# Graph layers on one core: a bias added by VectorE, and a new order of work in layer 1

**Trace summary.** The page is one execution under the profiler, slowest core; times in us unless marked ns, Lnnn a source line. Parts: engine busy times, 40 slices in busy tenths (PEclk is TensorE's granted clock), DMA queues, the critical chain, the costliest instruction groups (busy, mean ns, idle before and its releaser), DMA issues.

```text
span 5341.6 us, 75723 instructions
## 1 busy us (share of the span) xinstructions
PE 4060.4 (76%) x21631; PEld 2499.0 (47%) x21631; DVE 3893.4 (73%) x4090; ACT 1143.5 (21%) x1912; POOL 1940.5 (36%) x2019
## 2 busy tenths in 40 slices
PE   0677558999966776777762888859999999847777
PEld 0677535555544444444441555523333333346666
DVE  2777737767772777677773777759999999857777
ACT  0111113222322222222320122211111111123333
POOL 1000076444107333333104776336666667400000
PEclk9999966656567888888875666669999999979999
DMA  5544367777645544445423776632222222168886
GB/s 98 105 109 102 85 140 192 188 172 175 160 132 121 150 137 129 130 137 151 133 89 95 212 210 207 198 100 60 60 55 65 55 64 55 41 164 212 208 213 175
DMA packets 1242145, 705.56 MB, mean 132 GB/s; under 512 B 1151465, under 2 KB 1155920, under 8 KB 1241700
## 3 DMA queue, kind: packets, MB, share of 16 engines
q1 hardware_dynamic: 984852, 586.81, 40.1%
q0 software_dynamic: 63568, 72.46, 6.6%
q10 hardware_dynamic: 193536, 44.13, 4.2%
HBM read 432.08 MB, written 279.94 MB: 133 GB/s over the span
## 4 chain that ended last, share of the span: by engine, by line
PE 39%; DVE 31%; issue 15%; DMA 4%; SPq 3%; POOL 3%; ACT 2%; ACTq 2%; DVEq 1%; POOLq 0%
DVE C L2387 9%; PE PS L1199 8%; PE PS L1196 6%; PE PS L1215 6%; PE PS L1212 6%; DVE X L2215 3%; DMA messages_d<-GR 3%; POOL GR L879 2%; PE PS L1235 2%; DVE st L1902 2%; PE PS L1398 2%; ACTq L1607 2%; DVE A L2240 2%; DVE A L2205 2%; DVE A L1953 1%
## 5 line engine op out<-in xcount | busy, mean ns | idle before, releaser
L879 POOL DMA_INDIRECT GR<-h_odd,ix x1176 | 1141.6, 971 | 1254.3 <-issue 690.0
L879 POOL DMA_INDIRECT GR<-h_even,ix x784 | 770.9, 983 | 1311.9 <-DVEq L2175 1075.2
L2387 DVE SCALAR_TENSOR_TENSOR C<-X,relcol,PS 128x896 f32<-128x896 f32 x896 | 962.5, 1142 | 61.7 <-PE PS L1398 29.7
L1398 PE MATMUL PS<-C,WR 128*64 128x512 f32 x3584 | 861.4, 606 | 19.1 <-DVE C L2387 17.4
L2185 DVE TENSOR_TENSOR A<-PS,local 128x512 f32<-128x512 f32 x784 | 528.6, 690 | 374.0 <-PE PS L1199 240.9
L1551 ACT ACTIVATE TT<-PS 128x512 f32<-128x512 f32 x448 | 243.7, 544 | 1240.9 <-PE PS L1199 1050.0
L1902 DVE TENSOR_REDUCE st<-H 128x14 f32<-128x896 f32 x280 | 290.5, 1079 | 270.1 <-ACT H L1435 267.5
L1199 PE MATMUL PS<-A 128*64 128x128 f32 x3136 | 363.4, 347 | 162.9 <-DMA A<-messages_d 85.1
L1398 PEld LDWEIGHTS PS<-C,WR 128*64 128x64 f32 x3584 | 213.0, 136 | 541.3 <-DVE C L2387 395.2
L1065 PE MATMUL PS<-ones,A 128*128 128x1 f32 x1568 | 352.0, 353 | 136.1 <-DVE A L1953 132.6
L1199 PE MATMUL PS<-A,WIN 128*64 128x128 f32 x3136 | 372.1, 354 | 70.7 <-DVE A L2185 58.2
(11 more groups left out here) (272 smaller groups left out, 5666.7 us busy)
## 6 DMA issues: line engine op xcount, KB each, us to landing
x_stream<-X SPq DMA_DIRECT2D x84, 896.0 KB, 3.9
X<-x_stream SPq DMA_DIRECT2D x84, 896.0 KB
h_even<-H SPq DMA_DIRECT2D x56, 896.0 KB, 5.4
messages_d<-GR SPq DMA_DIRECT2D x112, 448.0 KB, 6.7
h_odd<-H SPq DMA_DIRECT2D x56, 896.0 KB, 5.7
H<-h_odd SPq DMA_DIRECT2D x56, 896.0 KB
X<-in_x SPq DMA_DIRECT2D x54, 896.0 KB
A<-messages_d SPq DMA_DIRECT2D x896, 32.0 KB
```

Of the source, the lines that this page charges most:

```text
L879: pool.indirect_dma_start(G[s][:, j * D:(j + 1) * D], None, SOURCE[phase], bass.IndirectOffsetOnAxis(ap=ix[s][:, j:j + 1], axis=0)).then_i ...
L1398: ins = nc.tensor.matmul(to[half * D:(half + 1) * D, :], weights, mask[:, lo:lo + SPLIT], start=r == 0, stop=r == RP - 1 + side)
L2387: v.scalar_tensor_tensor(out=to, in0=kinds, scalar=relcol[:, r:r + 1], in1=(TPS, TPD)[side][:, 0:CW], op0=ALU.is_equal, op1=ALU.mult).then ...
```

**Timings so far.**

| what | value |
|---|---|
| median of three runs | 5349.64 us |
| profiled execution, its time | 5343.4 us |
| its span | 5341.6 us |
| TensorE busy | 4060.4 us (76%) |
| VectorE busy | 3893.4 us (73%) |
| GpSimd busy | 1940.5 us (36%) |
| ScalarE busy | 1143.5 us (21%) |
| chain that ended last | PE 39%, DVE 31%, issue 15%, DMA 4% |

**Task.**

```python
h = relu(layernorm(x)); x = x + L0(h)   # h @ W, sums over edges scaled by degree, + b, then a bounded length
h = relu(layernorm(x)); x = x + L1(h)   # relu(h[src] + edge_attr @ We + be) summed; relu(z @ W1 + b1) @ W2 + b2; leaky relu; layernorm * gamma + beta
h = relu(layernorm(x)); x = x + L2(h)   # mean of h[src] over edges, @ W.T + b
h = relu(layernorm(x)); x = x + L3(h)   # attention over 16 relations
# the scaled layers: out = segment_sum(msgs, dst); L0 adds b to it; L2 gives (msg_sum / max(deg, 1)) @ W.T + b
```

**Patch.** In layers 0 and 2 the bias product and all that prepared it go; VectorE adds the bias after it has scaled the block. In layer 0 the node's own rows are turned with a transpose instead of an identity product. In layer 1 all 28 row loads come from SyncE, the rows are stored one block later, the second norm of a block runs one block later on VectorE, and TensorE's and ScalarE's items stand in a new order.

```diff
-                nc.tensor.matmul(RES[:, lo:lo + width], ET[at:at + NI, (s % 2) * P:(s % 2 + 1) * P],
-                                 bias_rows[at:at + NI, lo:lo + width], start=True, stop=False)
                 for c in range(lo, lo + width, P):
-                    ins = nc.tensor.matmul(RES[:, c:c + P], TT[:, c:c + P], (bdL2 if n else bd0)[:, :], start=False, stop=c + P == lo + width)
+                    ins = nc.tensor.matmul(RES[:, c:c + P], TT[:, c:c + P], (bdL2 if n else bd0)[:, :], start=True, stop=True)
...
                     step(v.tensor_tensor(rows(hidden_rows(s)), rows(RES), spread(nodes(rdeg if n else dinv, b), NI), ALU.mult))
                     dve.sem_inc(op_taken.sem, 1)
+                    u = hidden_rows(s)
+                    step(v.tensor_tensor(rows(u), rows(u), SIDE[:, 384:448].unsqueeze(1).broadcast_to([P, NI, D]), ALU.add))
+                    if n == 0:
+                        dve.sem_inc(u_made.sem, 1)
...
-                        nc.tensor.matmul(to, H[s][:, lo:lo + P], (ident if n == 0 else ident_eps)[:, 0:P], start=True, stop=False)
+                        if n == 0:
+                            nc.tensor.matmul(to, H[s][:, lo:lo + P], ident[:, :], start=True, stop=False, is_transpose=True)
+                        else:
+                            nc.tensor.matmul(to, H[s][:, lo:lo + P], ident_eps[:, 0:P], start=True, stop=False)
...
-                    for g in SP_GROUPS:
+                    for g in range(GROUPS) if n == 1 else SP_GROUPS:
...
-                after = {2: ((hidden, 0),), 3: ((product, 0),), 4: ((hidden, 1),), 5: ((product, 1),),
-                         6: ((hidden, 2), (product, 2), (hidden, 3), (product, 3))}
+                after = {2: ((hidden, 0),), 3: ((product, 0),), 4: ((hidden, 1),), 5: ((product, 1), (hidden, 2)),
+                         6: ((product, 2), (hidden, 3), (product, 3))}
...
-                    (square, root), (square2, root2) = norm_parts(1), norm_parts(1, 2)
-                    return [(attribute_tiles, 0, 0), t[0], h[0], t[1], square, r[0], h[1], root, first, t[2], r[1], h[2], second, t[3], square2,
-                            r[2], h[3], root2, r[3], third, (message_tiles, 0, 0)]
+                    square, root = norm_parts(1)
+                    square2, (root2, _, _) = norm_parts(1, 2)
+                    root2 = root2, AHEAD + 2, 0
+                    return [(attribute_tiles, 0, 0), t[0], h[0], root2, t[1], r[0], square, h[1], root, t[2], r[1], h[2], t[3], r[2],
+                            h[3], r[3], square2, (message_tiles, 0, 0)]
...
-                    return [o[0], o[1], (bend, late, 1), o[2], u_sum, o[3], u_center, o[4], var, o[5], (normed, late, 5), x_sum, o[6],
-                            x_center, (second_variance, late, VARIANCE_STEPS), (second_give, late, 2)]
+                    x_sum, x_center = ((part, late + 1, steps) for part, _, steps in (x_sum, x_center))
+                    return [o[0], x_sum, o[1], x_center, (bend, late, 1), o[2], u_sum, (second_variance, late + 1, VARIANCE_STEPS), o[3],
+                            u_center, (second_give, late + 1, 2), o[4], var, o[5], (normed, late, 2), (shifted, late, 2), o[6],
+                            (joined, late, 1)]
```

More of the change, by code:

```diff
@@ L269, in gnn_kernel @@
         eps1 = sb("eps1", [P, 1])
-        bias2 = sb("bias2", [D, D])
+        bias2 = GB[1][:, 512:640]
         lneps = sb("lneps", [P, 1])
@@ L315, in gnn_kernel @@
         MADE = {1: [OP[0], TP[0]], 3: OP[0:3]}
-        deg_turned_t, bias_rows = hm_off[0:D, :], HT[0:D, 0:W]
         BR0, BR2, BRL2 = (brows[:, P * i:P * (i + 1)] for i in range(3))
@@ L417, in gnn_kernel @@
         rows_turned = sem("rows_turned")
[L418 to L421, removed]
+        u_made = signal("u_made", {"node0": 4})
         search_in = sem("search_in")
@@ L613, in _ @@
             weight(bdM[0:R, :], REmb)
-            weight(bias2[0:32, :], b0.unsqueeze(0).broadcast_to([32, D]))
-            weight(bias2[32:64, :], bL2.unsqueeze(0).broadcast_to([32, D]))
+            for a, frm in ((0, b0), (D, bL2)):
+                weight(bias2[:, a:a + D], frm.unsqueeze(0).broadcast_to([P, D]))
             weight(gam[:, :], gamma.unsqueeze(0).broadcast_to([P, D]))
@@ L763, in windows @@
                             sp.dma_start(WIN[s % 2][:, lo:lo + D], msg_d[bass.ds(at[w], P), :]).then_inc(win_in[s % 2][g].sem, 16)
-                last = 2 if n == 1 else 1
+                last = 2 if n < 2 else 1
                 def together():
                     rotate(sp, [(e, -1, 0) for e in tiles] + [(keep_edges, 1, 0), (rows_of(node), AHEAD - 1, 0), (windows, AHEAD - 1, 0),
-                                                              (store(node), AHEAD + (2 if n == 0 else 1), 0)])
+                                                              (store(node), AHEAD + last, 0)])
                 def apart():
@@ L775, in apart @@
                     scatters_landed(edge)
-                    rotate(sp, [(load(node), 0, 0), (store(node), 1 + last, 0)])
+                    rotate(sp, [(load(node), 0, 0), (store(node), 3 if n == 1 else 2, 0)])
                 layer(sp, together, apart)
@@ L1203, in scaled_products @@
             def scaled_products(n, k, s, i, q):
-                node, at = f"node{n}", 32 if n else 0
+                node = f"node{n}"
                 pe.wait_ge(z_turned.sem, z_turned.value(node, k, 4 * s + q + 1))
                 if q == 0:
-                    pe.wait_ge(deg_ready.sem, deg_ready.value(node, k, s + 1))
                     if i is None or i > 0:
@@ L1338, in together @@
                 def together():
[L1339 to L1351, removed]
                     if n == 1:
@@ L1535, in message_tiles @@
                 act.sem_inc(messages_made.sem, 1)
[L1537 to L1540, removed]
             def z_turns(n, q):
@@ L1581, in u_squares @@
             def u_squares(k, s, i):
-                act.wait_ge(op_taken.sem, op_taken.value("node0", k, s + 1))
+                act.wait_ge(u_made.sem, u_made.value("node0", k, s + 1))
                 nc.scalar.activation(H[s][:, :], hidden_rows(s)[:, :], ACT.Square).then_inc(usquared.sem, 1)
@@ L1614, in together_parts @@
                     square, root = ((part, AHEAD + 2, 0) for part, _, _ in norm_parts(0))
-                    return [degrees(0), t[0], square, (u_squares, AHEAD + 1, 0), root, t[1], (lengths, AHEAD + 1, 0), first, t[2], second,
+                    return [t[0], square, (u_squares, AHEAD + 1, 0), root, t[1], (lengths, AHEAD + 1, 0), first, t[2], second,
                             t[3], third]
@@ L1618, in together_parts @@
                     h, r = [hiddens(q) for q in range(4)], [results(1, q) for q in range(4)]
-                    (square, root), (square2, root2) = norm_parts(1), norm_parts(1, 2)
-                    return [(attribute_tiles, 0, 0), t[0], h[0], t[1], square, r[0], h[1], root, first, t[2], r[1], h[2], second, t[3], square2,
-                            r[2], h[3], root2, r[3], third, (message_tiles, 0, 0)]
+                    square, root = norm_parts(1)
[3 more added lines that the diff above has]
+                            h[3], r[3], square2, (message_tiles, 0, 0)]
                 if n == 2:
                     square, root = norm_parts(2)
-                    return [degrees(2), t[0], first, t[1], square, second, t[2], root, third, t[3]]
+                    return [t[0], first, t[1], square, second, t[2], root, third, t[3]]
                 h, r = [h_turns(q) for q in range(4)], [results(3, nth) for nth in range(8)]
@@ L1643, in together @@
                 def together():
[L1644 to L1647, removed]
                     rotate(act, together_parts(n))
@@ L2206, in part @@
                     dve.sem_inc(op_taken.sem, 1)
-                return part, AHEAD + 1, 1
+                    u = hidden_rows(s)
+                    step(v.tensor_tensor(rows(u), rows(u), SIDE[:, 384:448].unsqueeze(1).broadcast_to([P, NI, D]), ALU.add))
+                    if n == 0:
+                        dve.sem_inc(u_made.sem, 1)
+                return part, AHEAD + 1, 2
             def bend(k, s, i):
@@ L2238, in normed, with shifted @@
                 step(v.tensor_tensor(rows(u), rows(C[s % 2]), spread(stat(s, 0), NI), ALU.mult))
+            def shifted(k, s, i):
+                u = hidden_rows(s)
                 for part, op in ((SIDE[:, 384:448], ALU.mult), (SIDE[:, 448:512], ALU.add)):
                     step(v.tensor_tensor(rows(u), rows(u), part.unsqueeze(1).broadcast_to([P, NI, D]), op))
-                joined(k, s, i)
             def by_h_rows(q):
@@ L2318, in together @@
                 def together():
[L2320 to L2323, removed]
+                    step(v.tensor_copy(SIDE[:, 0:P], iota[:, :]))
                     if n in (0, 2):
[L2325 to L2330, removed]
+                        step(v.tensor_copy(SIDE[:, 384:448], bias2[:, D // 2 * n:D // 2 * n + D]))
```

**Effect.** The edit saved 5.4% of the run time.

The kernel takes 5063.22 us (median of 4 runs, 5059.0 to 5067.82) against 5347.82 us before: a ratio of 0.9462, with a 95% interval from 0.943 to 0.9495, so about 285 us less. The profiled execution has a span of 5057.9 us, 283.7 us less than before.

The account below looks back on a forecast made before the run. The prediction took VectorE to bound layer 0 after the change, and mutual waits of VectorE and TensorE to cost layer 1. Its terms summed to minus 355 us, 4988 from 5343 profiled, eased to 5010 us, range 4910 to 5130.

Parts of the forecast that it names:

- Layer 1, forecast minus 150 us: Layer 1: later second norm and earlier squares fill most of the VectorE and TensorE waits; 36 us a block, minus 150 us.
- The row loads: Layer 1: SyncE gets 12 more row loads a block, one reason to take 36 us a block, not 31.
- Layer 0, forecast minus 140 us: Layer 0: bias products go, VectorE gains a 2.02 us pass and is the longer engine; 31 to 26 us a block.
- The identity product as a transpose: Layer 0: 9.4 us a block of identity products become transposes, perhaps half of that.
- Layer 2, forecast minus 55 us: Layer 2: TensorE loses 6.3 us a block, VectorE goes from 17.2 to 19.2 us; 22.5 to about 20.5 us a block.
- The preparations: Preparations of the turned degrees for the bias product go, an estimated 10 us.
- The way to a slower kernel: Layers 0 and 2: added pass on the chain (113 us), TensorE's relief idle; row queue cancels layer 1's gain; 5460 us, chance 0.03.

**Why the prediction was right on the whole and wrong in its parts.**

Forecast were 5010 us and a range from 4910 to 5130 us; measured were 5063.22 us, from 5347.82. The main cause of the 285 us is layer 1, which went from 1255.0 to 1079.9 us because its engines no longer stop each other so long at the end of a block. Layers 0 and 2 gave 74.7 and 31.0 us: TensorE's bias product was exchanged for a pass of VectorE of 2.02 us a block, and in layer 0 an identity product became a transpose, which is 28.2 of the 74.7 us.

That the total came near is in part luck. Layers 0 and 2 were forecast 89 us too high and layer 1 25 us too low, and the forecast had taken 22 us off its sum of 355 us because gains seldom come whole, not for a step that it named.

**Layer 1, forecast minus 150 us, measured minus 175.1 us.** The forecast read two waits as one knot: VectorE's 8.2 us a block behind ScalarE's squares, and TensorE's wait for the one-hot tiles. It took 36 us a block; measured were 35.2 us, from 41.6 us before. The wait for the squares fell to about 0.55 us a block. The forecast gave the whole of it to two things, the second norm running a block later and squares placed ahead of the last results. The first was a large part: with that norm put back in the same block the kernel took 5163.19 us and layer 1 108.1 us more. The second is not what the change does. In ScalarE's new list the first squares stand behind the first copy of results, where they stood ahead of it, and the second squares stand behind the last, where they stood ahead of the third. The new places of the squares, and the later store of the rows, were not tried alone.

What the forecast did not name is TensorE's third hidden product. With only that product behind the last sums again the kernel took 5140.13 us and layer 1 84.8 us more. ScalarE's wait for the hidden products, before it may copy them, was its largest from 1700 to 2700 us in the kernel before:

```profile
ACT HT L1559 <- PE PS L1235: 394.1, 72, 12.9
```

Counted the other way, layer 1 keeps 90.3 us of its gain without the early product and 66.9 us without the later norm, with the rest of the change in place both times; with both it gains 175.1 us, 18 us more than the two figures together. The rest of the change is in both figures: the row loads from SyncE alone, for one, made layer 1 of the old kernel 23.2 us shorter. So the two moves help each other by at least 18 us, and each is still worth something without the other; how much exactly is open, as a kernel with neither was not run.

The Trainium skill ("Perfetto Trace Analysis", "Tensor Engine Instruction (MATMUL, LD_WEIGHTS)") says that ScalarE and VectorE take their instructions strictly in the order of issue. The trace agrees, as squares whose input was ready at 2137.0 us started at 2142.57 us, behind the copy of that product and the row loads that ScalarE's list has ahead of them.

**The row loads.** The forecast held something back for 12 more loads a block on SyncE. It needed not: with all loads from SyncE and nothing else changed the old kernel took 5314.58 us against 5341.58, and with the loads split again the changed one took 5051.25 us, a ratio of 0.9445 (0.9414 to 0.9476) that holds the changed kernel's 0.9462.

**Layer 0, forecast minus 140 us, measured minus 74.7 us: the term that was mis-sized.** The forecast expected 26 us a block in place of 31: 23.7 us of VectorE's work with a tenth on top, times all 28 blocks. The work was right: 420.9 us busy in 18 blocks is 23.4 us. The block took 27.8 us. Of the 4.4 us between them, 2.6 us are waits of VectorE for TensorE's row sums, before it may write over one of three one-hot buffers (46.4 us in those 500 us), while TensorE stood 167.3 us for one-hot tiles. So a tenth on top was too little: VectorE was busy for 84%. The block before was mis-sized too. Over the whole layer it took 30.1 us and not 31, as the first five intervals from block to block took 133.9 us, 26.8 us each. They took 133.9 us after the change as well, so all of the gain from block to block lies in the other 22 intervals, 3.5 us each in the 16 that follow and 1.8 us each in the last six. What paces the first blocks is open.

**The identity product as a transpose.** Forecast was half of the busy time; it went from 263.2 to 160.4 us, which is 61% of it. With the bias product back and the transposes kept, layer 0 took 897.6 us, 28.2 us less than before. So of the 74.7 us the bias exchange gave 46.5 us.

**Layer 2, forecast minus 55 us, measured minus 31.0 us.** VectorE worked 18.7 us a block, forecast 19.2. A block took 21.1 us, forecast 20.5, and one took 22.1 us before, where the forecast had 22.5. So a block gained 1.0 us and not 2.

**The preparations, forecast minus 10 us.** Layer 0 began 11.2 us earlier, and with the bias product back it began at 674.2 us, as before.

**The way to a slower kernel.** It feared that VectorE's added pass lies on the chain. It does for the most part: with the bias left out the kernel took 4950.04 us, about 109 us less, and layers 0 and 2 were 97.6 us shorter, of 113 us that 56 passes of 2.02 us take. What that way left out is that the product's removal is worth more. Between the kernel with the product (ratio 0.9599) and the one with neither (0.9258) lie about 182 us, of which the pass takes back 109.

**What to carry to other kernels.**

Where two engines wait for each other in every block, look in the timeline for the one stretch in which both stand, and list which items stand ahead of the one each waits for. Moving an independent item ahead of a wait, or a dependent chain into the next block, gave 175.1 us of a layer of 1255.0 us here, with VectorE's work unchanged. When work moves from the engine that bounds a stage to another, price the stage by the new engine's busy time plus what it will wait for its partner: here it was busy for 84% and 89% of a block in the two layers. Take the old time of a block from the starts of one pass over all blocks of the layer, and see which of them the change can shorten: in layer 0 the first five intervals did not move.

**What the runs showed of the hardware.**

In layer 1 TensorE's granted clock fell while the engine stood, and came back only some time after it worked again. The kernel before, around the stall shown above (columns as in the stretches above):

```profile
2124.00:2128.00 4.00, 2.25 (x20) 1.88 (x18) 3.93 (x3) 1.19 (x2) 2.38 (x3) 1.00 0.54 112
2128.00:2132.00 4.00, 0.00 (x0) 0.00 (x0) 3.93 (x3) 0.00 (x0) 0.00 (x0) 0.72 0.07 16
2132.00:2136.00 4.00, 1.19 (x6) 0.80 (x6) 3.62 (x4) 0.00 (x0) 0.00 (x0) 0.50 0.00 0
2136.00:2140.00 4.00, 3.59 (x12) 1.30 (x8) 0.99 (x1) 0.38 (x1) 0.00 (x0) 0.50 0.00 0
2140.00:2144.00 4.00, 3.56 (x18) 3.50 (x18) 0.45 (x1) 2.02 (x4) 0.00 (x0) 0.57 0.15 33
```

After 8.56 us without work the clock was 0.50 (1.2 of 2.4 GHz), and the third hidden product took 2.08 us where its like took 1.12 us at 2121.12 us. So the stall cost twice. Layer 1's granted clock rose from 0.82 to 0.89 with the change; how much of the layer's gain comes through the clock was not measured. The changed kernel still has such stretches: it stood for 2.84 us until 2055.48 us, and from 2058 to 2062 us it was busy without a break at a granted clock of 0.56. The Trainium skill ("TensorE: Matmul & The Clock Gate", "What's actually happening") has the slow state as the default, which activity lifts; for the stretch above the trace agrees, with 0.50 behind the idle time; layer 0, next, shows a low clock under heavy activity.

A high busy share did not go with a high clock. In layer 0 before, TensorE was busy for 463.1 of 500 us (900 to 1400 us) at a granted 0.57, and with the bias product back and the transposes kept, 442.6 of 500 us at 0.57. Without the product it was busy for 326.7 of 500 us at 0.66 (800 to 1300 us). The products by the 28 rows of the bias table were there at the low clock and gone at the higher one; that they are its cause was not tried apart from the rest.
